# Window attention and MLP: both score halves ahead of the second half's values, a new order of SyncE's transfers, earlier x1 loads, weights loaded by rows

**Trace summary.** One profiled execution on the slowest core, in us unless ns is written; L12 is line 12 of the kernel. 1 busy time (PEld: TensorE's weight loads), 2 busy tenths in 40 slices (PEclk: granted clock), 3 DMA queues, 4 the chain that ended last, 5 costly groups with the idle time before them and its releaser, 6 DMA issues.

```text
span 1049.8 us, 30124 instructions
## 1 busy us (share of the span) xinstructions
PE 869.6 (83%) x11228; PEld 476.6 (45%) x11292; DVE 852.9 (81%) x1585; ACT 674.8 (64%) x1017; POOL 811.3 (77%) x969
## 2 busy tenths in 40 slices
PE   2799999999999999899998998989773988878740
PEld 2365555565565565556555555555440222222210
DVE  1569898899898888888888898898762489999985
ACT  0456666766676676666676666766652888888750
POOL 4287888888788888878888897888840369989895
PEclk9899999999999999999999999999985999999985
DMA  6245556556655655555565565555523368888865
GB/s 50 63 108 133 141 135 146 144 127 154 143 130 142 142 138 131 148 145 128 145 144 133 127 149 139 136 125 143 128 63 120 93 184 250 250 249 248 243 193 180
DMA packets 108168, 154.60 MB, mean 147 GB/s; under 512 B 36824, under 2 KB 38264, under 8 KB 108024
## 3 DMA queue, kind: packets, MB, share of 16 engines
q1 hardware_dynamic: 90068, 135.78, 51.3%
q0 software_dynamic: 17584, 16.90, 6.4%
q10 hardware_dynamic: 372, 0.00, 0.1%
HBM read 51.11 MB, written 34.28 MB: 81 GB/s over the span
## 4 chain that ended last, share of the span: by engine, by line
DMA 39%; DVE 31%; PE 10%; issue 9%; SPq 7%; POOL 2%; ACT 1%; DVEq 0%; POOLq 0%; another core or an unknown queue 0%; ACTq 0%
DMA work<-roots 26%; DMA placed<-root_scratch 10%; DVE work L496 8%; DVE work L492 6%; DVE work L480 4%; SPq L245 4%; DVE work L438 3%; DVE rdenm L429 3%; PE bank L576 2%; SPq L239 2%; DVE rden L424 2%; DMA y<-work 2%; PE bank L585 2%; PE bank L286 1%; DVE work L637 1%
## 5 line engine op out<-in xcount | busy, mean ns | idle before, releaser
L532 POOL TENSOR_SCALAR placed<-work,const_sb 128x512 f32<-128x512 f32 x512 | 416.9, 833 | 15.0 <-DVE work L480 15.0
L525 POOL TENSOR_SCALAR km<-work,rows_scale 128x512 f32<-128x512 f32 x128 | 108.4, 859 | 125.5 <-DVE work L477 125.5
L301 PE MATMUL bank<-placed,km 128*32 128x128 f32 x4096 | 192.4, 277 | 3.2 <-POOL placed L532 3.2
L286 PE MATMUL bank<-placed,work 128*32 128x144 f32 x4096 | 161.4, 291 | 18.3 <-DVE work L438 17.6
L606 ACT ACTIVATE placed<-bank,fc_b 128x1024 f32<-128x1024 f32 x128 | 134.6, 1113 | 42.3 <-PE bank L576 42.2
L301 PEld LDWEIGHTS bank<-placed,km 128*32 128x32 f32 x4096 | 150.4, 110 | 23.9 <-issue 19.6
L286 PEld LDWEIGHTS bank<-placed,work 128*32 128x32 f32 x4096 | 123.5, 110 | 76.2 <-ACT work L384 47.2
L370 ACT ACTIVATE work<-work 128x512 f32<-128x512 f32 x64 | 40.4, 631 | 147.8 <-DVE work L455 147.8
L363 ACT ACTIVATE row_exp<-bank 128x512 bf16<-128x512 f32 x128 | 75.0, 586 | 80.2 <-PE bank L301 80.2
L512 POOL TENSOR_TENSOR work<-work 128x256 f32<-128x256 f32 x128 | 92.7, 737 | 23.2 <-DVE work L449 23.2
L659 POOL TENSOR_TENSOR work<-placed,work 128x512 f32<-128x512 f32 x64 | 80.8, 1263 | 28.6 <-DVE placed L631 27.4
(11 more groups left out here) (114 smaller groups left out, 1616.1 us busy)
## 6 DMA issues: line engine op xcount, KB each, us to landing
work<-roots SPq DMA_DIRECT2D x192, 256.0 KB, 4.6
work<-x SPq DMA_DIRECT2D x64, 256.0 KB, 3.5
placed<-v_sb SPq DMA_DIRECT2D x512, 32.0 KB, 2.3
x_scratch<-work SPq DMA_DIRECT2D x64, 256.0 KB, 2.3
work<-x_scratch SPq DMA_DIRECT2D x64, 256.0 KB, 5.4
placed<-root_scratch POOLq DMA_DIRECT2D x64, 256.0 KB, 6.8
y<-work SPq DMA_DIRECT2D x64, 256.0 KB, 5.1
root_scratch<-root SPq DMA_DIRECT2D x11, 64.0 KB
```

The lines of the kernel that those rows point to most:

```text
L286: mm = nc.tensor.matmul(bank[32 * g:32 * g + 32, 6 + n // 2, (n % 2) * VW:(n % 2 + 1) * VW], P[:, half, n * 128 + g * 32:n * 128 + g * 32 ...
L301: mm = nc.tensor.matmul(s_ps[half][32 * jw:32 * jw + 32, cols(n)], km[:, s % 2, w, :, :].rearrange("p a m -> p (a m)"), qblk[:, s % 2, w, ...
L525: last = nc.gpsimd.tensor_scalar(km[:, s % 2, :, a, :], kn.rearrange("p (w m) -> p w m", m=N), rows_scale[:, a:a + 1], 1.0, ALU.mult, ALU. ...
L532: last = nc.gpsimd.tensor_scalar(qblk[:, s % 2, :, j * N:(j + 1) * N], qn.rearrange("p (w n) -> p w n", n=N), cst["c_mask_rows_ga"][:, j:j ...
```

**Starting point.**

| | before |
|---|---|
| time, median of 3 runs (lowest to highest) | 1044.84 us (1039.58 to 1048.57) |
| profiled execution: time, span | 1051.43 us, 1049.8 us |
| mean granted TensorE clock | 0.961 |
| busy over the span: PE, DVE, ACT, POOL | 869.6, 852.9, 674.8, 811.3 us |
| busy in 300 to 500 us: PE, DVE, ACT, POOL | 185.10, 175.78, 135.38, 170.00 us |
| busy in 850 to 1050 us: PE, DVE, ACT, POOL | 130.29, 176.33, 135.21, 171.61 us |
| the chain of waits: DMA, DVE, PE, SPq | 39%, 31%, 10%, 7% |
| spread roots on SyncE (`work<-roots`): from issue to landing | 4.6 us |
| last sums of the attention on PE (L348) end | 797.6 us |

**Computes.**

```python
qkv = xw @ qkv_w.T + qkv_b                       # xw: windows x 16 positions x 32 channels
qn = q / max(norm(q), 1e-12); kn = k / max(norm(k), 1e-12)
attn = softmax(qn @ kn.T * exp(min(logit_scale, log 100)) + bias)
a = (attn @ v) @ proj_w.T + proj_b               # bias: 16 * sigmoid(small MLP of relative positions)
x = x + layernorm(a) * g1 + b1
h = gelu(x @ fc1_w.T + fc1_b) @ fc2_w.T + fc2_b
x = x + layernorm(h) * g2 + b2
```

**Patch.**

- In iteration t TensorE makes both halves of the scores of step t - 2 and then the second half of the values of step t - 3; before, these values stood between the two halves.
- SyncE issues the roots' three loads first, then the v blocks, then the store of x1, then the load of x, which runs three steps ahead instead of two.
- The first four x1 loads of the MLP are issued inside the attention's last iterations, and the first six have a buffer of their own and wait only for their own store. The MLP's first matmuls wait for the PSUM banks that they overwrite, in another rotation of banks.
- qkv and fc1 weights are loaded by rows, four copies side by side, and transposed by a matmul with the identity.
- Steps 0 and 1 (and on VectorE 2) of the attention are put between the pieces of the bias set-up.

```diff
-X_LEAD, LAST_LAG = 2, 5
+X_LEAD, LAST_LAG = 3, 5
+X_FIRST = 6
@@ buffers
-        w_src = sb("w_src", [C, W_COLS])
+        qkv_nat, fc1_nat = sb("qkv_nat", [3 * C, GROUPS, C]), sb("fc1_nat", [HIDDEN, GROUPS, C])
+        proj_src = sb("proj_src", [C, C])
-        m_x, m_y, Y = mlp_work(X_RING), mlp_work(2), mlp_work(2)
+        m_x_first, m_x_rest, m_y, Y = sb("m_x_first", [128, X_FIRST, COLS]), mlp_work(X_RING - X_FIRST), mlp_work(2), mlp_work(2)
+        def m_x(s):
+            n = s % X_RING
+            return m_x_first[:, n, :] if n < X_FIRST else m_x_rest[:, n - X_FIRST, :]
@@ def attn_loads(eng, t):
-            if on(t, -X_LEAD):
-                ...
-            if on(t, LAST_LAG):
-                ...
             spread = lambda first: roots[first:first + 32, t % 2, :]...
             ...
+            if on(t, LAST_LAG):
+                s = t - LAST_LAG
+                wait(eng, "x1_ready", s + 1)
+                eng.dma_start(x1_dram[bass.ds(s, 1)].rearrange("o p n -> (o p) n"), x1[:, s % 2, :]
+                              ).then_inc(S[f"x1_stored{s % 2}"], 16)
+            if on(t, -X_LEAD):
+                s = t + X_LEAD
+                wait(eng, "xT_ready", s - 1)
+                eng.dma_start(X[:, s % 2, :], x_steps[bass.ds(s, 1)].rearrange("o p f -> (o p) f")
+                              ).then_inc(S[f"x_in{s % 2}"], 16)
@@ def attn_pe(eng, t):
             if on(t, 2):
                 scores_of(t - 2, 0)
-            if on(t, 3):
-                values_of(t - 3, 1)
             if on(t, 2):
                 scores_of(t - 2, 1)
+            if on(t, 3):
+                values_of(t - 3, 1)
@@ MLP
-            return bank[:, 2 * (n % 3):2 * (n % 3) + 2, :]
+            return bank[:, 2 * ((n + 2) % 3):2 * ((n + 2) % 3) + 2, :]
-                if s == 0:
+                if s < X_FIRST:
+                    wait(eng, f"x1_stored{s % 2}", 16 * (s // 2 + 1))
+                if s == X_FIRST:
                     wait(eng, "x1_stored0", 16 * (STEPS // 2))
                     wait(eng, "x1_stored1", 16 * (STEPS // 2))
@@ def mlp_pe(eng, t):
+                    if t == 0:
+                        wait(eng, "p_ready", 2 * STEPS)
+                        wait(eng, "aev_done", STEPS)
+                    if t == 1 and p == 0:
+                        wait(eng, "ln_done", STEPS + A_LAG)
...
+                wait(eng, "on_ready", 2 * STEPS)
@@ weights
-        weights = [(w_src[:, 0:3 * C], inputs["L0_conv_qkv_w"].rearrange("o c -> c o")),
-                   (w_src[:, 3 * C:3 * C + HIDDEN], inputs["L0_conv_fc1_w"].rearrange("o c -> c o")),
-                   (w_src[:, 3 * C + HIDDEN:], inputs["L0_conv_proj_w"]),
+        repeat = lambda w: w.unsqueeze(1).broadcast_to([w.shape[0], GROUPS, C])
+        weights = [(qkv_nat[:, :, :], repeat(inputs["L0_conv_qkv_w"])),
+                   (fc1_nat[:, :, :], repeat(inputs["L0_conv_fc1_w"])),
+                   (proj_src[:, :], inputs["L0_conv_proj_w"]),
@@ SyncE's program
+            attn_loads(sp, -1)
+            attn_loads(sp, 0)
+            sp.wait_ge(S["pool_zeros"], 1)
+            attn_loads(sp, 1)
             sp.wait_ge(S["setup_dve"], 7)
             for h in range(HEADS):
                 ...
-            sp.wait_ge(S["pool_zeros"], 1)
-            for t in range(STEPS + LAST_LAG):
+            for t in range(2, STEPS + LAST_LAG):
                 attn_loads(sp, t)
-            for t in range(-MLP_LEAD, STEPS + MLP_LAG + 1):
+                if t == STEPS + 1:
+                    for first in range(-MLP_LEAD, 0):
+                        mlp_loads(sp, first)
+            for t in range(STEPS + MLP_LAG + 1):
                 mlp_loads(sp, t)
@@ TensorE's program (VectorE's and ScalarE's likewise)
-            nc.tensor.matmul(bank[:, 7, 0:W_COLS], cst["c_chan_rows"][:, :], w_src[:, :], **one)
+            nc.tensor.matmul(bank[:, 7, 0:3 * C], qkv_nat[:, :, :].rearrange("o g c -> o (g c)"), cst["c_eye"][0:3 * C, 0:3 * C], **one)
+            nc.tensor.matmul(bank[:, 7, 3 * C:3 * C + HIDDEN], fc1_nat[:, :, :].rearrange("o g c -> o (g c)"), cst["c_eye"][:, :], **one)
+            nc.tensor.matmul(bank[:, 7, 3 * C + HIDDEN:4 * C + HIDDEN], cst["c_chan_rows"][:, :], proj_src[:, :], **one)
...
+            attn_pe(pe, 0)
             pe.wait_ge(S["setup_act"], 3)
...
+            attn_pe(pe, 1)
             pe.wait_ge(S["setup_dve"], 6)
             nc.tensor.matmul(bank[0:HEADS, 5, 0:N * N], cpb_t[:, :], cst["c_onehot"][:, :], **one).then_inc(S["ps_setup"], 1)
-            for t in range(STEPS + LAST_LAG):
+            pe.wait_ge(S["setup_dve"], 7)
+            for t in range(2, STEPS + LAST_LAG):
                 attn_pe(pe, t)
```

More of the change, by code:

```diff
@@ L95, in constants @@
         "c_chan_mean": same(C) / C,
+        "c_eye": eye,
         "c_center": eye - same(C) / C,
@@ L140, in window_block @@
         wq, wk, wv = (sb(n, [128, 128]) for n in ("wq", "wk", "wv"))
-        W_COLS = 3 * C + HIDDEN + C
-        w_src = sb("w_src", [C, W_COLS])
+        qkv_nat, fc1_nat = sb("qkv_nat", [3 * C, GROUPS, C]), sb("fc1_nat", [HIDDEN, GROUPS, C])
+        proj_src = sb("proj_src", [C, C])
         wp_nat, wp = sb("wp_nat", [128, 128]), sb("wp", [128, 128])
@@ L352, in attn_pe @@
                 scores_of(t - 2, 0)
+            if on(t, 2):
+                scores_of(t - 2, 1)
             if on(t, 3):
                 values_of(t - 3, 1)
-            if on(t, 2):
-                scores_of(t - 2, 1)
         def attn_act(eng, t):
@@ L555, in mlp_loads @@
                 wait(eng, "h_ready", 2 * (s - 5))
-                eng.dma_start(m_x[:, s % X_RING, :], x1_dram[bass.ds(s, 1)].rearrange("o p n -> (o p) n")
+                eng.dma_start(m_x(s), x1_dram[bass.ds(s, 1)].rearrange("o p n -> (o p) n")
                               ).then_inc(S[f"m_in{s % 6}"], 16)
@@ L576, in mlp_pe @@
                         mm = nc.tensor.matmul(h_pair(2 * t + p)[:, g % 2, :], w1[32 * g:32 * g + 32, :],
-                                              m_x[32 * g:32 * g + 32, t % X_RING, :], start=True, stop=True)
+                                              m_x(t)[32 * g:32 * g + 32, :], start=True, stop=True)
                     mm.then_inc(S["h_ready"], 1)
@@ L651, in mlp_pool @@
                 carrier(eng)
-                nc.gpsimd.tensor_scalar(m_x[:, s % X_RING, :], m_x[:, s % X_RING, :], ones[:, 0:1], y_shift[:, 0:1],
+                nc.gpsimd.tensor_scalar(m_x(s), m_x(s), ones[:, 0:1], y_shift[:, 0:1],
                                         ALU.mult, ALU.add).then_inc(S["mx_shifted"], 1)
@@ L658, in mlp_pool @@
                 wait(eng, "y_ready", s - 1)
-                nc.gpsimd.tensor_tensor(m_y[:, s % 2, :], m_t[:, s % 2, :], m_x[:, s % X_RING, :], ALU.add
+                nc.gpsimd.tensor_tensor(m_y[:, s % 2, :], m_t[:, s % 2, :], m_x(s), ALU.add
                                         ).then_inc(S["my_done"], 1)
@@ L710, in _ @@
             nc.tensor.matmul(bank[:, 1, 0:1], cst["c_head_rows"][:, :], ls_in[:, :], **one)
-            nc.tensor.matmul(bank[:, 1, 2:3], w_src[:, 3 * C:3 * C + HIDDEN], chan_in[:, B1:B1 + 1], **one)
-            nc.tensor.matmul(bank[:, 7, 0:W_COLS], cst["c_chan_rows"][:, :], w_src[:, :], **one)
+            nc.tensor.matmul(bank[:, 7, 0:3 * C], qkv_nat[:, :, :].rearrange("o g c -> o (g c)"), cst["c_eye"][0:3 * C, 0:3 * C], **one)
+            nc.tensor.matmul(bank[:, 7, 3 * C:3 * C + HIDDEN], fc1_nat[:, :, :].rearrange("o g c -> o (g c)"), cst["c_eye"][:, :], **one)
+            nc.tensor.matmul(bank[:, 7, 3 * C + HIDDEN:4 * C + HIDDEN], cst["c_chan_rows"][:, :], proj_src[:, :], **one)
             nc.tensor.matmul(bank[:, 3, 0:C], w2_nat[:, :], cst["c_center"][0:C, 0:C], **one)
@@ L721, in _ @@
             nc.tensor.matmul(bank[:, 2, 0:128], wp_nat[:, :], cst["c_center"][:, :], **one).then_inc(S["ps_setup"], 1)
+            nc.tensor.matmul(bank[:, 6, 2:3], w1[0:C, :], chan_in[:, B1:B1 + 1], **one)
             pe.wait_ge(S["setup_dve"], 3)
@@ L746, in _ @@
                                      ).then_inc(S["setup_act"], 1)
+            attn_act(act, 0)
             act.wait_ge(S["setup_dve"], 5)
             nc.scalar.activation(cpb_e[:, :], cpb_abs[:, :], ACT.Exp, scale=-1.0).then_inc(S["setup_act"], 1)
-            for t in range(STEPS + LAST_LAG):
+            for t in range(1, STEPS + LAST_LAG):
                 attn_act(act, t)
@@ L760, in _ @@
             nc.vector.memset(undo_bias[:], 0.5 * math.log(LN_SCALE))
+            attn_dve(dve, -1)
             dve.wait_ge(S["const_in"], 16 * loads)
@@ L779, in _ @@
             nc.vector.tensor_tensor(y_shift[:, :], bank[:, 0, B1:B1 + 1], chan[:, B2:B2 + 1], ALU.add)
-            nc.vector.tensor_tensor(fc1_b[:, :], fc1_b[:, :], bank[:, 1, 2:3], ALU.add)
             nc.vector.tensor_copy(w1[:, :], bank[:, 7, 3 * C:3 * C + HIDDEN])
@@ L788, in _ @@
             dve.wait_ge(S["ps_setup"], 3)
+            nc.vector.tensor_tensor(fc1_b[:, :], fc1_b[:, :], bank[:, 6, 2:3], ALU.add)
```

(6 more changed lines are left out.)

**Effect.** Faster: a run takes 3.7% less time than it did.

The changed kernel took 1005.76 us (median of 4 runs, 1003.79 to 1007.96) against 1044.59 us of the kernel before on the same chip: a ratio of 0.9631, 95% interval 0.9583 to 0.9679. That is 39 us faster, where 71 us were forecast; the time lies 2 us above the forecast range.

A forecast was written before the change was run, and what follows sets the result against it. A loop through SyncE was taken to bound the 11.5 us attention step, and after the change the busy engines at 10.8 us. 1044.8 less 44 (steps), 16 (start) and 11 (join) gave 974 us, range 946 to 1004.

The forecast's parts named there:

- the steps: Attention loop: a step falls from 11.5 to 10.8 us, 0.7 us times 63 steps, 44 us saved.
- the start: Before the steady loop: weight loads by rows save about 9 us, steps 0 and 1 inside bias set-up about 7 us.
- the join: Attention to MLP: early x1 loads let the first MLP matmul start 10 to 11 us earlier; 11 us taken.
- The main cause: Attention step: roots' loads wait behind x1's store on SyncE, costing VectorE 1.24 us a step; issuing them first opens the loop.
- the busy engines: Attention step after the loop opens: bound by TensorE, busy 10.7 us a step, and VectorE, 10.1 us; 10.8 us taken.
- The order of the scores: Attention step: both scores before second values cover TensorE's wait for VectorE's scaling, bring second exponential forward; second values 1.1 us later.
- The strongest way to slower: Attention steps: second values, 1.1 us later, delay VectorE's chain, q and k; 70 us lost against 27 gained, 1088 us; slower 0.03.

**Why the prediction was too high.**

The measured time is 1005.76 us; the forecast was 974 us, 946 to 1004. The sum had three terms, 44 us in the steps, 16 at the start and 11 at the join. The terms were read from an execution of 1051.43 us and taken off a median of 1044.8 us; the parts below are those between two profiled executions, 43.6 us in all, where the medians differ by 38.8.

- The main cause, which the forecast named: VectorE waited 1.24 us a step for the spread roots, because their loads stood behind the store of x1 in SyncE's order. That is right, with one condition that it did not name. The kernel before with the new order and the load of x three steps ahead, and nothing else, had a step of 10.90 us against 11.46 us, no wait of VectorE for a DMA, and a ratio of 0.9677 (0.9622 to 0.9733), 34 us on its chip: these two edits carry the gain of the steps, since the changed kernel's step was 10.91 us. With the order alone and x still two steps ahead a step took 15.4 us and the whole 1296 us, because the load of x then came after everything else in the iteration and VectorE needed it in the next one.
- The steps: 44 us were forecast (10.8 us a step, 0.7 saved, 63 times), 33.2 us came over 60 steps (0.55 each), and the drain, from the last step's square of q to the last x1, took 2.7 us back. The step that failed is the bound behind it, "the busy engines", with TensorE at 10.7 us. Leaving out 0.87 us of TensorE work left the step at 10.92 us. A loop of in-order programs sets it: values, VectorE's scaling, x1 and copy of q, ScalarE's square and logarithm, TensorE's finish of the scores, ScalarE's exponential and the next values. Taking 0.43 us of VectorE's sum out of it brought the step to 10.5 us early in the loop, with all of TensorE's work. Later SyncE, which needed 10.57 us to issue the transfers of a step there, waited only 4.3 of 300 us and by the trace held it; no run took issues away from it. That the forecast of 10.8 us came within 0.11 us of the measured 10.91 is luck: the engine that it rested on does not set the step. Why the drain took longer no run shows.
- The order of the scores: the forecast had it cover a wait of TensorE and bring the second exponential forward. It brought nothing: with the old order in the changed kernel the step was 10.93 against 10.91 us, and alone in the kernel before the ratio was 1.0014 (0.9985 to 1.0042). The wait that it was to cover, TensorE's for VectorE's scaling, was 7.6 us in 300 us of the kernel before, and the changed kernel has no such row left even with the old order.
- The start, as large a miss as the steps: 16 us were forecast, 9 for the weight loads and 7 for steps 0 and 1 inside the set-up; 3.4 us came. The weight loads' issue fell from 4.98 and 5.99 us to about 0.5 us each, but the small table loads of GpSimd's queue, 7.47 us in the chain, then came last, at 12.2 us, and TensorE began at 12.34 instead of 16.55 us: 4.2 us. Steps 0 and 1 did run early, step 0's square of q at 23.57 instead of 36.3 us; but the bias, needed in iteration 3, fell behind them. Its loads were issued at 41.76 instead of 27.94 us, behind the v loads of iteration 1, and VectorE's work on it took 5.9 instead of 3.9 us. Iteration 3 came 3.4 us earlier, and no more: less than the weight loads alone gave. With the bias loads issued 3.6 us earlier it came only 0.6 us earlier, counted from step 0's square of q, as VectorE's work on the bias took 8.0 us beside GpSimd. TensorE, idle for 7.4 us before iteration 3, began it at a granted clock of 0.50; from step 3 to step 4 it then took 11.98 us against 9.74 us, and 2.2 of the 3.4 us were gone. How much of that is the clock was not tested.
- The join: 11 us were forecast, 9.75 us came, in the way that was forecast. The MLP's first copy on VectorE came 12.2 us after the last x1 before and right behind it now; from the first to the last of these copies it took 200.0 us, against 196.5 before. With SyncE's order and the longer lead alone, all behind the last x1 still took 245.0 us, so the shorter join comes from the other edits.

The strongest way to slower, later second values holding up VectorE, did not show: VectorE's waits for values grew to 23.6 us in 28 steps (300 to 600 us), but with the old order of the scores they were the same 23.6 us.

**What to carry to other kernels.**

When a loop through a transfer queue is opened by moving one load forward, look at what that puts last in the queue, and give it a longer lead: here the same order was 23% slower with x two steps ahead and 3% faster with three. Before forecasting the next bound, walk one turn of every engine's program order in the trace; busy shares of 88% and more on three engines did not tell which loop was next, and TensorE's 98% was no floor. For a start that is to be overlapped, follow the part needed last, here the bias, through each queue, and not the part that gets to start first. Take the terms of a sum and the time that they are taken off from the same execution: here the profiled one was 6.8 us slower than the median.

**What the runs showed of the hardware.**

VectorE's short operations grew beside GpSimd. In the changed kernel's start the same copy took 0.74 us while GpSimd placed q, from 45.01 to 50.43 us, and 0.28 us right after it:

```profile
47.76 0.74 DVE L850 COPY shift<-bias_part 32x512 bf16<-32x512 bf16 x1
...
50.70 0.28 DVE L850 COPY shift<-bias_part 32x512 bf16<-32x512 bf16 x1
```

In the kernel before, with GpSimd idle, all three such copies took 0.28 us, and a subtraction of two small tiles 0.18 us instead of 0.48 to 0.56 us. It reaches into the loop that sets a step: x1's sum took 1.39 us (median) in the changed kernel, and 1.03 us near the end, at 758.31 us, when GpSimd was idle. What a step would be without that was not run. The Trainium skill, in "SBUF — State Buffer", section "Who interferes with whom", says that a copy of VectorE in its two-port mode, and an operation with two inputs in SBUF, share a port pair with GpSimd, and that the one that comes second waits for the whole instruction of the other. These rows agree in that the copy and the operations with two inputs lost time beside GpSimd, 0.46 us for the copy; one placing operation took 0.68 us (5.42 us for eight), so a wait for part of one would be enough. Whether this copy runs in that mode, and whether it is a lock and not a slowdown, these rows don't show.

An issue on SyncE was not of one price: most took 0.6 us, but with half of x1's sum two of the 13 issues of the step from 400.72 us took 1.45 and 1.52 us, and one of a later step 1.90 us. What stretches them was not tried.
